# One comparison of two repeated tensors in place of five comparisons with a number per row, in a graph network kernel

## What was changed

`hots_a` was written by five instructions, one per part, each comparing 384 codes (f16) with one number per row. It is written by one instruction that compares two tensors of 125 x 1920, each a view that repeats: the codes over the five parts, and the row's five numbers (f32) over 384 codes.

```diff
                 dve.wait_ge(s_codes[j], loads(layer, r))
                 if not (first and j == 0 and layer == 0):
                     dve.wait_ge(s_pick_a, c)
-                for m in range(PARTS):
-                    last = v.tensor_scalar(hot_a[:, m, :], code_s[j][:, 0:TRIPLE * P], rowpart[0:ROWS, m:m + 1],
-                                           None, ALU.is_equal)
-                last.then_inc(s_hot_a, 1)
+                v.tensor_tensor(hot_a, code_s[j][:, 0:TRIPLE * P].unsqueeze(1).to_broadcast([ROWS, PARTS, TRIPLE * P]),
+                                rowpart[0:ROWS, :].unsqueeze(2).to_broadcast([ROWS, PARTS, TRIPLE * P]),
+                                ALU.is_equal).then_inc(s_hot_a, 1)
```

## What the kernel has to compute

```python
h = jnp.maximum(_layernorm(x, axis=-1), 0.0)
for i in range(3):
    W = (edge_attr @ ew[i] + eb[i]).reshape(E, 16, 16)
    msg = jnp.einsum('ei,eio->eo', h[src], W)
    agg = jax.ops.segment_sum(msg, dst, num_segments=12500)
    h = agg + h @ rw[i] + rb[i]
    if i < 2:
        h = _batchnorm(h, gamma[i], beta[i])
    h = jax.nn.relu(h)
return x + h @ pred_w + pred_b
```

## Baseline

| | |
|---|---|
| median of 3 runs | 7166.87 us (7160.62 to 7167.56) |
| the profiled execution | 7170.03 us, span 7168.2 us |
| TensorE busy | 7059.5 us (98%), 61790 matmuls |
| VectorE busy | 6502.6 us (91%), 11117 instructions |
| ScalarE busy | 5346.9 us (75%) |
| GpSimd busy | 5319.7 us (74%) |
| gathers (L430) | 5481, mean 959 ns |
| one-hots `hots_a` (L825) | 3915 instructions, busy 1407.1 us together |
| 500 to 1500 us of the span | TensorE busy 1000.00 us, VectorE 935.97 us, 792 gathers, granted clock 1.00 |

### Profiler output for the unedited kernel

One profiled execution on the slowest core, in us unless ns is written; L12 is line 12 of the kernel. 1 busy time (PEld: TensorE's weight loads), 2 busy tenths in 40 slices (PEclk: granted clock), 3 DMA queues, 4 the chain that ended last, 5 costly groups with the idle time before them and its releaser, 6 DMA issues.

```text
span 7168.2 us, 197655 instructions
## 1 busy us (share of the span) xinstructions
PE 7059.5 (98%) x61790; PEld 6529.8 (91%) x61790; DVE 6502.6 (91%) x11117; ACT 5346.9 (75%) x16494; POOL 5319.7 (74%) x5527
## 2 busy tenths in 40 slices
PE   6999999999999899999999999989999999999999
PEld 6999999999999699999999999969999999999997
DVE  8999999999999799999999999979999999999996
ACT  5777777777777577777777777757777777777775
POOL 6777777777777677777777777767777777777775
PEclk8999999999999999999999999999999999999999
DMA  2122211211212122221112112112222211211121
GB/s 64 32 33 32 32 32 32 32 32 32 33 32 32 26 32 32 32 33 32 32 32 33 32 32 33 32 26 33 32 32 32 32 32 32 32 32 32 32 33 28
DMA packets 620034, 232.59 MB, mean 32 GB/s; under 512 B 431106, under 2 KB 619055, under 8 KB 619732
## 3 DMA queue, kind: packets, MB, share of 16 engines
q1 hardware_dynamic: 444596, 186.77, 10.2%
q0 software_dynamic: 175392, 45.25, 9.6%
HBM read 225.53 MB, written 5.94 MB: 32 GB/s over the span
## 4 chain that ended last, share of the span: by engine, by line
PE 33%; POOL 31%; issue 17%; DMA 10%; DVE 7%; DVEq 1%; POOLq 1%; SPq 0%; ACT 0%; ACTq 0%
POOL zxs L430 31%; PE ps_p L517 26%; DMA zxs<-h_table,src_s 6%; DVE zxs L911 4%; DMA src_s<-in_src 4%; PE ps_g L546 3%; PE ps_g L564 1%; DVE hots_a L825 1%; DVE picked L884 1%; PE ps_g L562 0%; PE ps_p L607 0%; PE ps_p L609 0%; DVEq L932 0%; PE ps_p L605 0%; DVE zxs L907 0%
## 5 line engine op out<-in xcount | busy, mean ns | idle before, releaser
L430 POOL DMA_INDIRECT zxs<-h_table,src_s x5481 | 5257.9, 959 | 1742.4 <-issue 1593.2
L517 PE MATMUL ps_p<-h_split,hots_a 125*128 125x320 f32 x23490 | 3647.4, 312 | 30.8 <-DVE hots_a L825 18.1
L517 PEld LDWEIGHTS ps_p<-h_split,hots_a 125*128 125x128 f32 x23490 | 3461.4, 188 | 32.4 <-DVE hots_a L825 18.9
L654 ACT ACTIVATE hots_b<-code_s,rowpart_neg 125x256 fp32r<-125x256 f16 x3915 | 1651.8, 498 | 1591.9 <-PE ps_p L517 1562.5
L517 PE MATMUL ps_p<-h_split,hots_b 125*128 125x320 f32 x15660 | 2505.4, 314 | 0.0
L517 PEld LDWEIGHTS ps_p<-h_split,hots_b 125*128 125x128 f32 x15660 | 2299.0, 188 | 175.5 <-issue 175.5
L668 ACT ACTIVATE onehot<-iota,fact_s 128x32 f32<-128x32 f32 x9396 | 2066.2, 306 | 14.8 <-DMA fact_s<-x_all 14.8
L911 DVE TENSOR_TENSOR zxs<-ps_g,zxs 128x1536 f32<-128x1536 f32 x783 | 1376.3, 1758 | 297.9 <-DMA zxs<-h_table,src_s 243.7
L884 DVE TENSOR_TENSOR picked<-ps_p,masks 128x960 f32<-128x960 f32 (+1 forms) x1566 | 1544.2, 986 | 43.6 <-PE ps_p L517 16.8
L825 DVE TENSOR_SCALAR hots_a<-code_s,rowpart 125x384 fp32r<-125x384 f16 x3915 | 1407.1, 425 | 88.6 <-PE ps_p L517 66.9
L660 ACT ACTIVATE hots_b<-hots_b 125x1280 fp32r<-125x1280 f32 x783 | 998.2, 1275 | 24.9
(11 more groups left out here) (116 smaller groups left out, 915.1 us busy)
## 6 DMA issues: line engine op xcount, KB each, us to landing
code_s<-code_table SPq DMA_DIRECT2D x783, 156.2 KB
zxs<-h_table,src_s POOLq DMA_INDIRECT x5481
attr_s<-in_edge_attr SPq DMA_DIRECT2D x783, 48.0 KB
src_s<-in_src SPq DMA_DIRECT2D x783, 6.0 KB
fact_s<-facts_table SPq DMA_DIRECT2D x780, 9.0 KB
facts_table<-x_all SPq DMA_DIRECT2D x1, 2349.0 KB, 7.5
g_sum<-in_dst SPq DMA_DIRECT2D x1, 1566.0 KB, 16.0
h_table<-zxs SPq DMA_DIRECT2D x12, 125.0 KB
```

Of the source, the lines that this page charges most:

```text
L430: pool.indirect_dma_start(out=to, out_offset=None, in_=h_table, in_offset=bass.IndirectOffsetOnAxis(ap=rows[:, t:t + 1], axis=0)).then_inc ...
L517: last = mm(ps_p[:, bank, 0:PART * D], hot[:, m, k * P:(k + 1) * P], h_split[:, h, m, :], start=(m == 0 and h == 0), stop=(m == PARTS - 1 ...
L654: last = nc.scalar.activation(hot_b[:, m, :], code_s[j][:, TRIPLE * P:], ACT.Abs, bias=rowpart_neg[0:ROWS, m:m + 1])
```

## On the chip

Run time went up by 13.2%.

The changed kernel takes 8115.49 us (8108.91 to 8116.59, 4 runs) against 7167.22 us for the kernel before beside it: a ratio of 1.1322 (95% interval 1.1304 to 1.134), 948.3 us more. The span of the profiled execution is 8107.0 us.

A forecast was written before the change was run, and what follows sets the result against it. TensorE was taken to set the pace at 8.84 us a chunk; VectorE would need 8.27 + 0.41 + 0.18 = 8.86 us. About 0.06 us a chunk, 47 us over 783 chunks, gave 7214 us, range 7155 to 7340.

The forecast's parts named there:

- VectorE's time alone: VectorE per chunk: 8.27 us busy, 0.41 us longer comparison and 0.18 us short gaps, 8.86 us against TensorE's 8.84.
- the 0.41 us of the sum: Extra VectorE time per chunk for the new comparison: 2.16 us against 1.75 us for the five old ones.
- a longer hold of GpSimd: Far slow tail at GpSimd's gathers: half of 2.16 us a chunk would make 8000 us; left outside the range.
- the 0.25 us comparison: Existing VectorE comparison of two tensors, 100 elements, beside gathers; taken to show nothing of a longer GpSimd hold.

## Looking back

### Why the prediction was wrong

**The main cause.** The new comparison reads two tensors from SBUF, and while it runs GpSimd's gather stands still. In the changed kernel one gather in nearly every chunk lasts 1.9 to 2.8 us instead of 0.94 us, and GpSimd's gathers take 6205.1 us of busy time instead of 5257.9 us. GpSimd had no slack: in the kernel before, 792 gathers of 0.959 us, with about 0.30 us to issue each, took 997 of the 1000 us from 500 to 1500. So its 947 us came out as 948 us of kernel time. Three runs show it. With the row's numbers read from PSUM, the comparison took the same 2153 ns, the mean gather fell from 1132 to 947 ns, and the kernel took 7185.45 us instead of 8115.49. With the comparison cut into five of the same kind, gathers lasted at most 1.36 us from 500 to 6500 us, and the kernel took 7397.93 us. With the comparison as in the change but six gathers a chunk instead of seven, one tile's rows left out, it took 7186.32 us.

**Who sets the pace before: right, but half used.** The prediction said that TensorE is busy all the time and that GpSimd keeps almost the same pace, seven gathers of 1.26 us in a chunk of 8.84 us. Both readings hold. It then summed VectorE's time alone. Anything added to GpSimd had no slack to vanish in, and this should have made GpSimd's term the first one to price.

**The length of the new comparison: right.** Forecast 2.16 us, from 0.25 us for 100 elements and 1.758 us for 1536; measured 2.153 us. The increase was a little smaller than the 0.41 us of the sum: the five old comparisons took 1407.1 us over 783 chunks, 1.80 us a chunk and not 1.75, so 0.36 us came on top.

The Trainium skill's page "VectorE: DVE Perf Modes", section on the TRN2 errata, gives (N + 151) / 0.96 ns for an f32 add of two tensors. As an estimate that is 2157 ns for 1920 elements, and this trace agrees with 2153 ns.

**What that length costs: right in kind, a little large.** VectorE was to need 8.86 us a chunk against TensorE's 8.84, with a time of 7214 us. With the hold taken away by the PSUM input, the kernel took 7185.45 us: 19 us over the kernel before, where 47 us were forecast. VectorE's waits for gathered rows fell from 243.7 to 3.1 us, 0.31 us a chunk, which paid for most of the longer comparison, as the prediction said waits would. TensorE was busy for 997.27 of the 1000 us from 500 to 1500, where it had been for all of them; 2.7 us lost in each 1000 is the 19 us.

**The step that failed.** The prediction saw that a longer hold of GpSimd could make 8000 us, and even saw gathers of 1.01 us beside the old comparisons. It left the hold outside the range because "the 0.25 us comparison beside gathers shows nothing of it", so the sum had no term for it. Measured, the gathers of a chunk became 1.21 us longer together (7 x 0.173 us, means of 1132 against 959 ns). The row of the 0.25 us comparison could not carry the decision. By the traces a held gather has 0.82 us left when the VectorE instruction ends, so only the first 0.12 us of its 0.94 us meet the hold, and a gather that began 0.28 us before a comparison was not held. In the trace of the kernel before, the 0.25 us comparison ran from 3012.35 to 3012.60, in the late part of a gather that had begun at 3011.57, and the next gather began at 3012.89. It met no early part, and it could have delayed one by 0.25 us at most. The long two-tensor instruction of the kernel before, the product of 1536 elements, shows no hold either, but it reads one of its inputs from PSUM (`ps_g`). The timeline of before has a gather that begins 0.10 us into it and takes 0.95 us:

```profile
3007.72 1.76 DVE L911 TENSOR_TENSOR zxs<-ps_g,zxs 128x1536 f32<-128x1536 f32 x1 [0.82 <-DMA zxs<-h_table,src_s]
...
3007.82 0.95 POOL L430 DMA_INDIRECT zxs<-h_table,src_s  x1 [0.30 <-issue]
```

So no row of before tested the case at issue, two long inputs from SBUF, and silence was taken for evidence. The only hint was the gather of 1.01 us beside the old comparisons: its delay ended with the comparison of 0.35 us that it had met, and for an instruction six times as long that means up to 2 us.

The Trainium skill's page "SBUF — State Buffer", section "Who interferes with whom", says that VectorE and GpSimd share one pair of SBUF ports, that a VectorE instruction with two SBUF inputs contends with a GpSimd instruction that reads SBUF, and that one with at most one SBUF input, outside the two-port modes, does not. By that rule the change would hold the gathers, which read their row numbers from SBUF. The traces agree on both sides: 2.40 us with two SBUF inputs, 0.94 us with one. The same section reports a probe in which an instruction of two tensors did not stall a DMA issued by GpSimd, and infers that such an instruction takes only the read side of the shared pair, while making the descriptors needs the write side. For these gathers the measurement decides: they stood still.

### What to carry to other kernels

None of the variants beat the five comparisons with a number per row, 7167 us. Before making one long two-input VectorE instruction out of short ones, look at what GpSimd does beside it. If both inputs lie in SBUF, price one held GpSimd instruction for each of them, up to its whole length (a gather of 0.94 us took up to 2.87 us here, beside a comparison of 2.16 us). Where GpSimd has no slack, put one input in PSUM (7185 us here instead of 8115), keep the instructions short, or leave GpSimd room. A row tests a hold only if it has the same kinds of inputs in the same memories and is long enough to be met.

### What the runs showed that was not expected

- The hold ends with each instruction even when they stand back to back: with five comparisons of two SBUF tensors in 2.43 us, the gather beside them took 1.35 us.
- The old comparisons with a number per row held GpSimd too, each for its own 0.35 us: a gather that began at 3020.38 us beside the last of five took 1.02 us and ended 0.82 us after it (3021.40 against 3018.83 + 1.75 = 3020.58). The mean gather was 959 ns beside them and 947 ns with the PSUM input.
- Moving an operand from SBUF to PSUM did not change the length of the 1920-element comparison: 2153 ns both ways.
- Five comparisons of 384 elements took 2.43 us where one of 1920 took 2.15 us. The kernel took 7397.93 us with the five against 7185.45 us with the one that reads from PSUM, 212 us more with VectorE full in both.
